# Cross-attention and a routed feed-forward layer on one core: the routing table by one-hot matmuls, gates applied at eviction, expert outputs added by the scatter, an end stage without TensorE

## What was changed

The table of seats is no longer scattered to DRAM. Each step DVE splits a token's seat number into a row (0 to 127) and a unit, writes eight one-hot fp16 arrays, the unit's one weighted by the token's code, and PE adds their products into a PSUM bank over all batches; the ranks stay summed in that bank too. The gates are computed in the steps (POOL, with one exp on ACT ahead of its second high part) and stored as 8 more columns of `tokens_dram`, so a gathered row brings its gates. `y_out` multiplies by the gate, and the scatter adds to one array `sums_dram`, into which SP has stored `xn2` too; each scatter waits for the one before. DVE adds ln_b to x1 in the first 32 blocks. In the end stage SP loads one array, DVE measures, POOL does one norm for two batches and multiplies by ln_w, and DVE adds x1; ACT normalises and stores.

Its core, with the new functions:

```diff
-    slot_table = nc.dram_tensor("slot_table", (UNITS * P, 2), I32).ap()
-    tokens_dram = nc.dram_tensor("tokens_dram", (TOK, D), F32).ap()
-    expert_rows = nc.dram_tensor("expert_rows", (TOPK * TOK + UNITS * P, D), F32).ap()
+    SEATS = E * PER_EXPERT
+    tokens_dram = nc.dram_tensor("tokens_dram", (TOK, D + E), F32).ap()
+    sums_dram = nc.dram_tensor("sums_dram", (TOK + UNITS * P, D), F32).ap()
...
-        b_lg = bank[5][:, 0:TJ * E].rearrange("p (j e) -> p j e", j=TJ)
-        b_rank = bank[5][:, 64:64 + TJ * E].rearrange("p (j e) -> p j e", j=TJ)
-        b_w = [bank[6][:, :], bank[7][:, :]]
+        b_lg = bank[2][:, 320:320 + TJ * E].rearrange("p (j e) -> p j e", j=TJ)
+        b_w = [bank[5][:, :], bank[6][:, :]]
+        b_seats = bank[7][:, 0:SEATS]
+        b_rank = bank[7][:, SEATS:SEATS + TJ * E].rearrange("p (j e) -> p j e", j=TJ)
...
-                sp.dma_start(table_v[i * P:i * P + n, :], pad_rows[i][0:n].rearrange("p q c -> p (q c)")).then_inc(table_blank, 16)
...
+            def store_gates(m, p):
+                b = 2 * m + p
+                sp.wait_ge(gated, b + 1)
+                sp.dma_start(tok_v[:, bass.ds(b, 1), :, D:].rearrange("p a j e -> p (a j) e"), cw[p][:, :, :]).then_inc(cw_stored[p], 16)
...
+                    sp.dma_start(tok_v[:, bass.ds(r, 1), :, 0:D].rearrange("p a j d -> p (a j) d"), xn2[pr][:, :, :]).then_inc(xn2_stored[pr], 16)
+                    sp.dma_start(sums_v[:, bass.ds(r, 1), :, :].rearrange("p a j d -> p (a j) d"), xn2[pr][:, :, :]).then_inc(xn2_stored[pr], 16)
                 if ahead:
                     load_weights(*measure)
+                if keep is not None:
+                    store_gates(*keep)
...
-                r = sp.value_load(row[0:1, bass.ds(j, 1)], min_val=0, max_val=UNITS - tb)
-                sp.dma_start(idx_all[:, bass.ds(j, 1), 0:tb, :].rearrange("p a j c -> p (a j c)"),
-                             slot_table[bass.ds(r * P, tb * P), :].rearrange("(p j) c -> p (j c)", j=tb)).then_inc(idx_loaded[p], 16)
...
+            for b in range(NB):
+                at_least(sp, sums_loaded[b % 4], 16 * (b // 4))
+                sp.dma_start(z_all[:, b, :, :], sums_v[:, b, :, :]).then_inc(sums_loaded[b % 4], 16)
...
-                    nc.gpsimd.tensor_copy(rows_now[p][:, :, :], ids[:, bass.ds(b * n, n), :]).then_inc(rows_copied, 1)
-                    pool.wait_ge(rows_copied, b + 1)
-                    alone(pool, slots_ready, b + 1, tally_pool)
-                    for a in range(n):
-                        nc.gpsimd.indirect_dma_start(
-                            out=slot_table, out_offset=bass.IndirectOffsetOnAxis(ap=slots[p][:, a:a + 1], axis=0),
-                            in_=rows_now[p][:, a, :], in_offset=None).then_inc(published[p], 16)
+                    k = 2 * m + p
+                    alone(pool, top_self, TOPS * k + TOPS, tally_pool)
+                    nc.gpsimd.tensor_tensor(gap[:, :], mx[p][:, :, 1], mx[p][:, :, 0], ALU.subtract).then_inc(gate_diff, 1)
+                    alone(pool, gate_exp, k + 1, tally_pool)
+                    nc.gpsimd.tensor_scalar(gate_sum[:, :], gap[:, :], 1.0, None, ALU.add).then_inc(gate_self, 1)
+                    alone(pool, gate_self, 4 * k + 1, tally_pool)
+                    nc.gpsimd.tensor_tensor(gate2[:, :, 0], gate_sum[:, :], minus_one[:, :], ALU.pow).then_inc(gate_self, 1)
+                    alone(pool, gate_self, 4 * k + 2, tally_pool)
+                    nc.gpsimd.tensor_tensor(gate2[:, :, 1], gap[:, :], gate2[:, :, 0], ALU.mult).then_inc(gate_self, 1)
+                    alone(pool, gate_self, 4 * k + 3, tally_pool)
+                    nc.gpsimd.tensor_tensor(gate_oh[:, :, :, :].rearrange("p j k e -> p (j k) e"),
+                                            oh[p][:, :, :, :].rearrange("p j k e -> p (j k) e"),
+                                            gate2[:, :, :].rearrange("p j k -> p (j k)").unsqueeze(2).to_broadcast([P, TJ * TOPK, E]),
+                                            ALU.mult).then_inc(gate_self, 1)
+                    alone(pool, gate_self, 4 * k + 4, tally_pool)
+                    at_least(pool, cw_stored[p], 16 * m)
+                    nc.gpsimd.tensor_tensor(cw[p][:, :, :], gate_oh[:, :, 0, :], gate_oh[:, :, 1, :], ALU.add).then_inc(gated, 1)
...
+                r = pool.value_load(row[0:1, bass.ds(j, 1)], min_val=0, max_val=UNITS - tb)
                 at_least(pool, gathered[p], landed(m))
-                tb = tiles(m)
-                nc.gpsimd.tensor_copy(gidx[p][:, 0:tb], idx_all[:, bass.ds(j, 1), 0:tb, 0].rearrange("p a j -> p (a j)")).then_inc(gidx_ready, 1)
+                nc.gpsimd.tensor_copy(gidx[p][:, 0:tb], seat_token[:, bass.ds(r, tb)]).then_inc(gidx_ready, 1)
                 pool.wait_ge(gidx_ready, j + 1)
                 alone(pool, xg_mm, j - 1, tally_pool)
+                alone(pool, gate_kept, j - 1, tally_pool)
...
+                at_least(pool, scattered[1 - p], landed(m + p))
+                nc.gpsimd.tensor_copy(sidx[p][:, 0:tb], seat_target[:, bass.ds(r, tb)]).then_inc(sidx_ready, 1)
                 pool.wait_ge(sidx_ready, j + 1)
                 alone(pool, y_ready, j + 1, tally_pool)
                 for t in range(tb):
                     nc.gpsimd.indirect_dma_start(
-                        out=expert_rows, out_offset=bass.IndirectOffsetOnAxis(ap=sidx[p][:, t:t + 1], axis=0),
-                        in_=y_sb[p][:, t, :], in_offset=None).then_inc(scattered[p], 16)
+                        out=sums_dram, out_offset=bass.IndirectOffsetOnAxis(ap=sidx[p][:, t:t + 1], axis=0),
+                        in_=y_sb[p][:, t, :], in_offset=None, compute_op=ALU.add).then_inc(scattered[p], 16)
 
             pool.wait_ge(blocks_ready, 1)
+            pool.wait_ge(seats_ready, 2)
...
+            def norm_pair(q):
+                pool.wait_ge(stats3, q + 1)
+                nc.gpsimd.tensor_scalar(nmu3[:, q, :], mv3[:, q, :, 0], -1.0, None, ALU.mult)
+                nc.gpsimd.tensor_scalar(ve3[:, q, :], mv3[:, q, :, 1], EPS_FFN, None, ALU.add).then_inc(norm3_self, 1)
+                pool.wait_ge(norm3_self, 2 * q + 1)
+                nc.gpsimd.tensor_tensor(scale3[:, q, :], ve3[:, q, :],
+                                        minus_half[:, :, :].rearrange("p w j -> p (w j)"), ALU.pow).then_inc(norm3_self, 1)
+                pool.wait_ge(norm3_self, 2 * q + 2)
+                nc.gpsimd.tensor_tensor(shift3[:, q, :], nmu3[:, q, :], scale3[:, q, :], ALU.mult).then_inc(rn3_ready, 1)
+
+            def weigh(b):
                 pool.wait_ge(zn_ready, b + 1)
-                at_least(pool, o_ready, b - 1)
-                nc.gpsimd.tensor_tensor(zw_sb[p], zn_sb[p], lnw_bc[:, :].unsqueeze(1).to_broadcast([P, TJ, D]),
+                nc.gpsimd.tensor_tensor(z_all[:, b, :, :], z_all[:, b, :, :], lnw_bc[:, :].unsqueeze(1).to_broadcast([P, TJ, D]),
                                         ALU.mult).then_inc(zw_ready, 1)
 
-            finish(0, 0)
-            finish(0, 1)
-            affine(0, 0)
-            finish(1, 0)
-            affine(0, 1)
-            finish(1, 1)
-            affine(1, 0)
-            with pool.Fori(2, NB // 2) as m:
-                finish(m, 0)
-                affine(m - 1, 1)
-                finish(m, 1)
-                affine(m, 0)
-            affine(NB // 2 - 1, 1)
+            norm_pair(0)
+            for q in range(1, PAIRS):
+                norm_pair(q)
+                weigh(2 * q - 2)
+                weigh(2 * q - 1)
+            weigh(NB - 2)
...
-                    nc.tensor.matmul(b_rank[:, 0, :], before[:, :], chosen[:, 0, :], start=True, stop=False)
-                    nc.tensor.matmul(b_rank[:, 0, :], ones_bf[:, :], seen[:, :], start=False, stop=True)
-                    nc.tensor.matmul(b_rank[:, 1, :], before[:, :], chosen[:, 1, :], start=True, stop=False)
-                    nc.tensor.matmul(b_rank[:, 1, :], ones_bf[:, :], chosen[:, 0, :], start=False, stop=False)
-                    nc.tensor.matmul(b_rank[:, 1, :], ones_bf[:, :], seen[:, :], start=False, stop=True).then_inc(rank_mm, 1)
...
+                    nc.tensor.matmul(b_rank[:, 0, :], before[:, :], chosen[:, 0, :], start=first, stop=True, skip_group_check=True)
+                    nc.tensor.matmul(b_rank[:, 1, :], ones_bf[:, :], chosen[:, 0, :], start=False, stop=True, skip_group_check=True)
+                    nc.tensor.matmul(b_rank[:, 1, :], before[:, :], chosen[:, 1, :], start=False, stop=True,
+                                     skip_group_check=True).then_inc(rank_mm, 1)
...
+                    pe.wait_ge(slot_self, SLOTTED * k2 + 1)
+                    nc.tensor.matmul(b_rank[:, 0, :], upto[:, :], chosen[:, 0, :], start=False, stop=True, skip_group_check=True)
+                    nc.tensor.matmul(b_rank[:, 0, :], ones_bf[:, :], chosen[:, 1, :], start=False, stop=True, skip_group_check=True)
```

(68 more changed lines are left out.)

415 lines of the change are left out of this document (149 added, 266 removed).

## The computation

```python
xn  = layernorm(x, eps=1e-5)
p   = softmax((xn Wq.T + bq) (ctx Wk.T + bk).T / 16)
x1  = x + p (ctx Wv.T + bv)
xf  = layernorm(x1, eps=1e-5)
l   = xf Wr.T + br                       # 8 logits of each token
g   = softmax(the two largest of l)
z   = xf + sum over the two experts e of g_e * (gelu(xf W1[e].T + b1[e]) W2[e].T + b2[e])
out = x1 + layernorm(z, eps=1e-12) * ln_w + ln_b
```

## Baseline

| | us |
|---|---|
| median of 3 runs | 688.09 (687.54 to 689.16) |
| span of the profiled execution | 699.0 |
| its own time | not listed |
| PE, DVE, ACT, POOL busy | 611.3 (87%), 402.7 (58%), 298.9 (43%), 316.7 (45%) |
| granted TensorE clock, last eighth of the span | 0.5 |
| moved | 61.48 MB, mean 88 GB/s |

### One profiled run, no edit

How to read it: one execution, slowest core, us unless ns; L and a number is a source line. 1 busy time by engine, 2 the same in 40 slices (tenths; PEclk the granted TensorE clock), 3 DMA queues, 4 the chain that set the end, 5 groups by cost and what they waited for, 6 DMA issues and landing times.

```text
span 699.0 us, 18311 instructions
## 1 busy us (share of the span) xinstructions
PE 611.3 (87%) x5018; PEld 519.9 (74%) x5019; DVE 402.7 (58%) x1201; ACT 298.9 (43%) x717; POOL 316.7 (45%) x536
## 2 busy tenths in 40 slices
PE   5998888878648999999999999999999999953775
PEld 4998777777536889989899898998989887631232
DVE  1587766776564546455464554645546454428785
ACT  2687656665233333333423334333343333315452
POOL 3125655666643233434345343453434433216775
PEclk8899999998558999999999999999999999995555
DMA  7456656546423111111111111111111111028712
GB/s 227 134 167 110 157 149 145 118 128 164 82 79 114 34 41 53 51 39 60 38 53 53 38 60 45 45 53 38 60 38 53 46 39 40 24 87 257 251 60 90
DMA packets 53731, 61.48 MB, mean 88 GB/s; under 512 B 12840, under 2 KB 46976, under 8 KB 53568
## 3 DMA queue, kind: packets, MB, share of 16 engines
q1 hardware_dynamic: 40480, 38.16, 20.2%
...
...
## 4 chain that ended last, share of the span: by engine, by line
PE 62%; DMA 10%; POOL 8%; issue 8%; DVE 5%; ACT 2%; SPq 2%; another core or an unknown queue 2%; DVEq 1%; POOLq 1%; ACTq 0%
PE bank L842 10%; PE bank L844 9%; PE bank L843 9%; PE bank L864 9%; PE bank L866 9%; PE bank L865 9%; DMA w2lo<-expert_rows 4%; POOL slot_table L575 3%; PE bank L821 2%; DMA x<-in_x_dram 2%; POOL rn L547 1%; DMA stage<-in_L_ffn_W_dram 1%; DVE st L1142 1%; POOL w1lo L648 1%
## 5 line engine op out<-in xcount | busy, mean ns | idle before, releaser
L1021 ACT ACTIVATE stage<-bank,b1s 128x256 f32<-128x256 f32 (+1 forms) x312 | 124.7, 451 | 190.6 <-PE bank L844 186.2
L842 PE MATMUL bank<-xnt,w1hi 128*128 128x256 f16 (+1 forms) x624 | 164.8, 266 | 6.9 <-issue 3.5
L843 PE MATMUL bank<-xnt,w1hi 128*128 128x256 f16 (+1 forms) x624 | 164.0, 265 | 0.0
L844 PE MATMUL bank<-xnt,w1lo 128*128 128x256 f16 (+1 forms) x624 | 164.0, 265 | 0.0
L606 POOL DMA_INDIRECT expert_rows<-xn,sidx x71 | 70.7, 996 | 195.7 <-DVE xn L1290 183.5
L1280 DVE CAST stage<-stage 128x512 f16<-128x512 f32 (+1 forms) x156 | 62.7, 402 | 164.8 <-PE bank L866 161.2
L864 PE MATMUL bank<-w2hi,stage 128*128 x568 | 154.9, 273 | 2.1 <-DVE xn L1290 1.8
L865 PE MATMUL bank<-w2lo,stage 128*128 x568 | 154.8, 273 | 0.0
L866 PE MATMUL bank<-w2hi,stage 128*128 x568 | 154.8, 273 | 0.0
L1282 DVE TENSOR_TENSOR stage<-stage 128x512 f16<-128x512 f32 (+1 forms) x156 | 100.7, 645 | 5.4
L592 POOL DMA_INDIRECT xn<-tokens_dram,gidx x71 | 70.6, 995 | 43.3 <-issue 34.5
...
## 6 DMA issues: line engine op xcount, KB each, us to landing
...
```

The costliest lines, as they stand in the source:

```text
L842: nc.tensor.matmul(dst, w1hi[:, col], xhi[:, k, 0:bt], start=(k == 0), stop=False)
L843: nc.tensor.matmul(dst, w1hi[:, col], xlo[:, k, 0:bt], start=False, stop=False)
L844: ins = nc.tensor.matmul(dst, w1lo[:, col], xhi[:, k, 0:bt], start=False, stop=(k == KD - 1))
L1021: ins = nc.scalar.activation(h32[:, c * bt:(c + 1) * bt], f_h[q][:, (c % 2) * bt:(c % 2 + 1) * bt], ACT.Gelu, bias=b1s[p][:, c:c + 1], sca ...
```

## Measured

Run time went down by 2.6%.

The changed kernel takes 671.46 us (median of 4 runs, 669.32 to 672.68) against 688.62 before: ratio 0.9739, 95% interval 0.9712 to 0.9765, 17 us faster. The forecast was 647.0 with a range of 635 to 664. The direction was right; the size was not.

The account below looks back on a forecast made before the run. TensorE was taken to bound the expert stage, chains of small operations on four engines the steps and end stage. Terms summed to -41.8 us, giving 657.2 of span, times 0.984 = 647 us; range 635 to 664.

Parts of the forecast that it names:

- B: Ten steps between the norms at 50.80 and 151.57: 9.2 us each, 92 for 100.8, so -8.8 us.
- A: Start: ACT no longer waits for the table's blanks, -1.2 us once.
- C: From 151.57 to the last `chosen`: stalls and POOL's queue of scatters priced in four publish steps, -3.2 us.
- D: Last `chosen` to first planning operation: the wait of 3.71 goes, one-hot operations of 2.0 come, -1.7 us.
- E: Planning to the first late `low_part`: gate block goes, `beyond` and seats operations come, +1.6 us.
- F: Late weight groups: gathers issued at once, first matmul waits on the late groups, not the gather, -2.9 us.
- G: Expert stage: PE stays the limit despite added DVE and POOL work, 0; were the cover gone, +47 us.
- H: End stage: seven pairs of batches at 5.1 us, end at 673.4 rather than 699.0, -25.6 us.
- R1: Steps: the remote stall stays, or one-hot work merely replaces the scatter on the path; 657 to 669 us, chance 0.15.
- R3: Expert stage: one-at-a-time scatters delay fetches and TensorE; slower than before if a landing exceeds 9.5 us; chance 0.03.
- R2: End stage: full lock on the port DVE and POOL share, pair 5.9 us; +5.6, 652 us, chance 0.2.
- R4: Steps: the additions hide entirely, 8.0 to 8.4 us each; 635 to 639 us, chance 0.1.

Follow-up runs that it names:

- b1: The kernel before, unchanged, profiled once more: own time 682.12 us, span 680.4; median of 7 runs on this chip 683.70 us.
- a2: The changed kernel with its steps all written out instead of eight written out and a loop: 660.09 us, ratio to before 0.9637.
- a6: a5 with every one-hot operation of DVE done twice: a step takes 10.38 us, the ten steps 103.88 (one execution).
- a5: The changed kernel with steps written out, exp late, seats' matmuls behind the fourth transpose group, x1 by TensorE in the end stage: 651.24 us, ratio 0.9533.
- a1: The changed kernel with ACT's exp of the gates moved behind the step's last high part: 662.60 us, ratio to before 0.9681.
- a4: The changed kernel with x1 brought to PSUM by TensorE in the end stage: 662.64 us, ratio to before 0.9721.
- b2: The kernel before with all 64 table scatters moved behind the steps: 748.1 us (a single execution), the ten steps 8.32 us each on average.
- b3: The kernel before with its steps all written out: 684.33 us, ratio to before 1.0021.

## Afterwards

### Why the prediction was wrong, point by point

The forecast is 647.0. The profiled execution took 672.68 (the median is 671.46). The difference of 25.7 us has two parts.

**The scale, 11.9 us.** "I sum in span time and scale by 688.09/699.0" took the difference between a disturbed execution and the median for a property of the profile. An own time is its span plus some 1.7 in every execution listed, so 657.2 of span would have been 658.9. The step that failed is the one that sets the profile beside the runs: 1.6% was a warning, and I turned it into a factor. The stages other than B stand in b1 within 2.1 us of the rows they were read from, and B's 92 was built up step by step and not from the disturbed 100.8, so nothing called for taking 10 us off the sum. The factor alone does not make the forecast wrong: 658.9 would still be 12.6 under the median. The prediction also set the noise at 1.4 us, from three runs within 1.6; on the chip of b1 seven runs of the same kernel lie 8.3 us apart, so one profiled execution may stand some us from the median, but not 12.

**The terms, 13.8 us of span.** Each beside its measured value, and beside the ordinary profile of before:

| term | forecast for the stage | measured | before, ordinary |
|---|---|---|---|
| A, start to the norm at batch 5 | 49.6 | 51.45 | 49.04 |
| B, ten steps | 92.0 | 97.96 | 88.27 |
| C, to the last `chosen` | 31.1 | 33.12 | 32.26 |
| D, to planning | 4.8 | 7.36 | 4.74 |
| E, planning | 8.6 | 8.44 | 6.98 |
| F, late groups | 10.0 | 10.08 | 12.69 |
| G, expert stage | 407.9 | 407.16 | 407.73 |
| H, end stage | 53.1 | 55.43 | 78.69 |

The last two columns were not measured together, so only their large differences tell something.

A: that norm starts anywhere from 47.7 to 51.6 in the other profiles, of both kernels' versions alike. The forecast gain of 1.2 is lost in that spread.

B is the step whose mechanism failed, and it failed twice. Its base: the stall of 2 us was called "remote", the scatters' end stood 0.9 us ahead, and I priced it as theirs with R1 as the doubt. Its absence from every other profile of before took 12.5 us out of the base. That turns the sign of B (forecast -8.8, against an ordinary profile +9.7) and leaves the sum as it is, because the 92 was built up on its own. And its price: "the exp's wait covers them" held the one-hots for free. What the runs show in its place: in a written step DVE has 8.7 us of work (86.75 in ten steps of a2) for 8.9 and is the limit; a6 shows every one-hot added coming out in the time. I had looked for a ring and for PE's share and never summed DVE's column: 73.15 us of operations in the earlier trace rows, less those removed, plus 1.7 a step, comes to some 86, all but the whole of a2's 89. The 9.2 us came out near the measured 8.9 of a written step by the wrong reason, and the loop's 1.4 more, with TensorE's slow clock in every second step, was nowhere in the working. Over 10 us a step was named as a sign of being wrong, and in the loop it is 10.3.

C took 2.0 more than forecast; its DVE is busy 30.00 of 33.12 us (22.38 of 32.26 in b1), which fits the same limit, but no run was made for it. D: "the wait of 3.71 goes, one-hot operations of 2.0 come" was right for DVE and forgot PE's order, where the late weights' transposes stand behind the seats' matmuls and those behind the one-hots. In the timeline after:

```profile
186.33 0.34 DVE L1112 TENSOR_SCALAR w2hi<-seat_iota,seat_unit,codes 128x256 f16<-128x256 f16 x1
...
186.72 1.04 PE L782 MATMUL bank<-w2hi 128*128 128x256 f16 x4 [1.47 <-DVE w2hi L1112]
...
188.65 0.60 ACT L897 ACTIVATE w1hi<-bank 128x512 f16<-128x512 f32 x1 [2.76 <-PE bank L685]
...
189.28 0.69 DVE L1045 SCALAR_TENSOR_TENSOR w1lo<-bank,w1hi 128x512 f16<-128x512 f32 x1 [2.01 <-ACT w1hi L897]
```

DVE waits 2.01 us and only then plans. a5 takes that out, 7.36 to 4.75, and it is the order on PE that does it: the exp late alone (a1) and the steps written out alone (a2) leave the stretch at 7.36 and 7.35.

E, F and G held within 0.8. The scatters of R3 did queue: POOL's copy waits for the landing of the one before.

```profile
613.29 1.57 POOL L580 DMA_INDIRECT sums_dram<-xn,mt  x1 [3.27 <-DVE xn L1240]
...
617.17 0.19 POOL L576 COPY mt<-wv_ext 128x1 int32 x1 [2.31 <-DMA sums_dram<-xn,mt]
618.19 1.56 POOL L580 DMA_INDIRECT sums_dram<-xn,mt  x1 [0.83 <-POOL mt L576]
622.05 3.12 SPq L474 DMA_DIRECT2D w1hi<-sums_dram  x5
```

From its start to the loads that wait for it the last one takes 3.86 us, the 3.9 that I took between bounds of 2.4 and 8, far from the 9.5 at which R3 decides. H: it starts 1.8 us after `y_out` is done (616.38) and not 0.8, because it waits for the scatter before it; the loads give that back, the first statistics starting 2.75 us after them. The pair of batches cost 5.07, forecast 5.1. The 2.3 us missed are at the end: behind POOL's last multiplication, which ends at 665.51, I put one addition of 0.7 us, where DVE works on until 667.87.

```profile
663.55 0.85 DVE L1310 TENSOR_TENSOR w1hi<-w1hi,ctx_sb 128x512 f32<-128x512 f32 x1 [3.62 <-ACT w1hi L1009]
664.32 3.55 DVE L1301 TENSOR_TENSOR w1hi<-w1hi,x 128x512 f32<-128x512 f32 x4
```

Four additions are left for the end because of DVE's order: its own multiplication of the last batch stands ahead of them and waits until 663.52 for ACT, while POOL has the first of the four ready at about 662.6. And they are slow for the port: in a4, with the same order and x1 in PSUM, they take 2.52 us and DVE ends 1.3 us after POOL instead of 2.4. So about 1.0 of the 1.7 missed there is the port and the rest the order.

R2 was the mechanism, and a milder size than the full lock: 5.9 charged POOL with both additions whole, and 5.07 was measured. R4's 8.0 to 8.4 would have needed a DVE that was free. R1's time (657 to 669) came nearest. Its stall did not occur, but its second reading, that the one-hot work merely replaces the scatter on the path, is close to what happened. The direction was right by H: the end stage won 23 us, while the steps lost.

### What stays open

What made DVE and ACT wait for something remote in one execution of before and in none of the others profiled (b1, b2, b3) is not known. It was not tried to provoke it. The code says more than the word remote: `slot_e` waits there for the last rank matmul and ACT's `xnt` for the transposes of `xn`, both of PE, and the rows of before have these done more than 2 us earlier:

```profile
107.23 0.17 PE L772 MATMUL bank<-seen,ones_bf 128*128 128x8 bf16 x1
107.25 0.64 PE L723 MATMUL bank<-ident,xn 128*128 128x128 f32 x4
...
110.00 0.58 ACT L972 COPY xnt<-bank 128x512 f32<-128x512 f32 x1 [2.11 <-remote]
```

In b1 `slot_e` starts 0.2 us behind the end of the same matmul. What held the release back in the first profile stays open, and so does whether the scatters had a part in it. Open too is how much of the loop's cost is TensorE's clock and how much is waits, and why a step of the loop is longer than a written one when the clock is full.
